# Routing work of a mixture-of-experts block in another order: slots of the second set before the first square, third tile's rows before the last two powers, last shared sums before the terms

**Trace summary.** How to read it: one execution, slowest core, us unless ns; L and a number is a source line. 1 busy time by engine, 2 the same in 40 slices (tenths; PEclk the granted TensorE clock), 3 DMA queues, 4 the chain that set the end, 5 groups by cost and what they waited for, 6 DMA issues and landing times.

```text
span 158.3 us, 3070 instructions
## 1 busy us (share of the span) xinstructions
PE 133.8 (85%) x1039; PEld 114.2 (72%) x1040; DVE 82.6 (52%) x218; ACT 74.1 (47%) x154; POOL 72.8 (46%) x125
## 2 busy tenths in 40 slices
PE   6978889999989999679989353699999999999950
PEld 2544868868858777369889152599999999998640
DVE  1779986977987954740880100513333343731724
ACT  3126645856837663452632100535555555554500
POOL 4494962202227663800067775355445454555400
PEclk9999999999999999999999955579999999999996
DMA  4843893693400001169573119812677100820052
GB/s 122 263 150 132 243 246 138 163 264 134 135 0 4 17 17 34 34 174 283 186 234 103 51 47 283 297 41 85 218 258 234 64 33 16 274 79 21 0 166 83
DMA packets 15246, 21.08 MB, mean 133 GB/s; under 512 B 1890, under 2 KB 11238, under 8 KB 15232
## 3 DMA queue, kind: packets, MB, share of 16 engines
q1 hardware_dynamic: 13184, 18.28, 38.6%
q0 software_dynamic: 1472, 2.14, 4.1%
q10 hardware_dynamic: 576, 0.47, 0.9%
HBM read 16.20 MB, written 5.60 MB: 138 GB/s over the span
## 4 chain that ended last, share of the span: by engine, by line
PE 66%; another core or an unknown queue 8%; DVE 7%; ACT 7%; DMA 4%; issue 4%; POOL 3%; POOLq 0%; ACTq 0%; DVEq 0%
PE ps L1240 16%; PE ps L1227 15%; PE ps L1078 10%; PE ps L1062 6%; PE ps L974 4%; PE ps L1050 4%; ACT p_area L574 3%; PE ps L1044 3%; PE ps L1183 2%; DMA g_area<-y_dram 2%; PE ps L1212 2%; DMA y_dram<-x_area,g_area 1%; POOL slots_dram L529 1%; DVE x L941 1%
## 5 line engine op out<-in xcount | busy, mean ns | idle before, releaser
L910 DVE TENSOR_TENSOR hid<-n_area 128x512 f32<-128x512 f32 x38 | 26.3, 692 | 50.5 <-ACT n_area L640 32.8
L543 POOL DMA_INDIRECT y_dram<-x_area,g_area x30 | 30.2, 1006 | 25.8 <-ACT x_area L656 18.8
L640 ACT ACTIVATE n_area<-ps 128x512 f32<-128x512 f32 x38 | 22.7, 597 | 26.3 <-PE ps L1227 16.5
L529 POOL DMA_INDIRECT slots_dram<-rows,slot x16 | 16.2, 1012 | 18.0 <-DVE rows L826 12.4
L1240 PE MATMUL ps<-w,hid 128*128 128x128 f32 x128 | 19.0, 296 | 5.5 <-issue 3.7
L1240 PEld LDWEIGHTS ps<-w,hid 128*128 128x128 f32 x128 | 17.2, 209 | 6.1 <-issue 3.9
L1227 PE MATMUL ps<-v_area,p_area 128*128 128x128 f32 x112 | 17.3, 294 | 3.3 <-issue 3.3
L1078 PE MATMUL ps<-v_area,p_area 128*128 128x72 f32 x160 | 19.0, 273 | 0.0
L1078 PEld LDWEIGHTS ps<-v_area,p_area 128*128 128x128 f32 x160 | 18.6, 192 | 0.0
L1227 PEld LDWEIGHTS ps<-v_area,p_area 128*128 128x128 f32 x112 | 15.5, 209 | 4.0 <-issue 4.0
L1227 PE MATMUL ps<-v_area,w 128*128 128x128 f32 x128 | 17.3, 277 | 0.7 <-issue 0.7
(11 more groups left out here) (149 smaller groups left out, 171.8 us busy)
## 6 DMA issues: line engine op xcount, KB each, us to landing
p_area<-w_all SPq DMA_DIRECT2D x14, 512.0 KB, 3.8
w<-w_all SPq DMA_DIRECT2D x9, 512.0 KB, 3.8
g_area<-slots_dram SPq DMA_DIRECT2D x7, 264.0 KB, 4.0
slots_dram<-empty SPq DMA_DIRECT2D x1, 1122.0 KB, 8.4
slots_dram<-empty SPq DMA_DIRECT2D x1, 858.0 KB, 8.1
x_area<-x SPq DMA_DIRECT2D x2, 256.0 KB, 3.3
y_dram<-x_area,g_area POOLq DMA_INDIRECT x30
g_area<-y_dram SPq DMA_DIRECT2D x2, 192.0 KB
```

The costliest lines, as they stand in the source:

```text
L529: pool.indirect_dma_start(out=slots_dram, out_offset=bass.IndirectOffsetOnAxis(ap=slot[:, k, q:q + 1], axis=0), in_=rows[:, q, k, :], in_o ...
L543: pool.indirect_dma_start(out=y_dram, out_offset=bass.IndirectOffsetOnAxis(ap=xg[:, i, ID:ID + 1].bitcast(U32), axis=0), in_=y_sb[:, i % Y ...
L640: act.activation(r[:, u % RSLOTS, :], ps[:, UP_BANK[u % UPBANKS], :], ACT.Relu).then_inc(relu_done, 1)
L910: dve.tensor_tensor(hid[:, u % HSLOTS, :], r[:, u % RSLOTS, :], r[:, u % RSLOTS, :], ALU.mult)\
```

**Starting point.**

| what | value |
|---|---|
| median of 3 runs | 160.96 us (160.74 to 161.11) |
| the profiled execution, its own time | 160.37 us |
| its span | 158.3 us |
| PE busy | 133.8 us (85%) |
| PEld busy | 114.2 us (72%) |
| DVE busy | 82.6 us (52%) |
| ACT busy | 74.1 us (47%) |
| POOL busy | 72.8 us (46%) |
| mean granted TensorE clock | 0.949 |

**Task.**

```python
x = x + cross_attention(ctx, ctx, layernorm(x), mask, Wv, Wk, Wq, Wo, bo)
flat = layernorm(x).reshape(T, D)                      # T = 1024, D = 128
probs = softmax(flat @ router_w.T)                     # 8 experts
topk_p, topk_i = top_k(probs, 2)
combine = zeros(T, E).at[t, topk_i].add(topk_p / topk_p.sum(-1))
mlp = lambda x, fc, proj: square(relu(x @ fc.T)) @ proj.T     # 128 -> 512 -> 128
out = sum(mlp(flat, w_fc[e], w_proj[e]) * combine[:, e] for e in range(E))
out = x + out + mlp(flat, shared_fc, shared_proj)
```

**Change tried.** On GpSimd the rows of tile 2 are sent ahead of the powers of tiles 6 and 7. On ScalarE the exponentials of the second set's gaps are taken before the first group is read. On VectorE the whole slot computation of the second set comes ahead of the square of the first expert tile, and the last two tiles' shared sums are added ahead of the terms of tiles 3 to 5. On TensorE two more matmuls on zeros stand ahead of the last transpose, and the second set's ranks come one shared block earlier.

```diff
             send_rows(0, 1)
+            send_rows(0, 2)
             root_inverse2(split + 3)
-            send_rows(0, 2)
             root_inverse2(split + 4)
...
             copy_rows(NT - 1)
+            gap_exps(1)
             read_group(0)
             for i in range(NTILE):
                 relu(block_of(i))
-                if i == 1:
-                    gap_exps(1)
...
-            square(block_of(0))
             read_ranks(1)
             count_extra(1)
             place_extra()
             slots_by_expert()
             assign()
             weigh(1)
+            square(block_of(0))
             square(block_of(1))
...
             add_shared(TB, half, NTILE + 2)
+            add_shared(half, NT, NTILE + 3)
             add_terms(1, SETS[0][1], half, 2)
-            add_shared(half, NT, NTILE + 3)
             add_terms(1, half, NT, 3)
...
             up_shared(0, 3, FT)
+            keep_warm(2, PROB_BANK)
             transpose_xn2(NT - 1)
             keep_warm(2, PROB_BANK)
             logits(NT - 1)
-            down_shared(0, 2)
+            down_shared(0, 1)
             ranks(1)
-            down_shared(2, 3)
+            down_shared(1, 2)
             transpose_group(0)
-            down_shared(3, FT)
+            down_shared(2, FT)
```

**After the run.** New time over old: 0.9706, so faster.

The changed kernel takes 156.9 us (median of 10, 155.7 to 157.45) against 161.12 us before (median of 10, 160.74 to 162.54), a ratio of 0.9706 with a 95% interval of 0.9667 to 0.9746. The profiled executions took 160.37 and 156.03 us, their spans 158.3 and 154.0 us.

What follows compares the result with a forecast made beforehand. Routing hand-offs between about 62 and 101 us and VectorE's end were taken to bound it; path terms together 2.4 us (158.6 us), or stall 5.3 plus end 0.4 us (155.2 us); predicted 156.0 us, 8 in 10 between 153.3 and 159.2.

Steps and rivals of the forecast that it cites:

- The power of tile 7: GpSimd, first set: with the row send before it moved into idle time, norm, transpose and shared blocks come about 0.9 us earlier.
- The added warm-up matmuls: TensorE: the added matmuls fall into its idle time and cost nothing.
- The wait of 1.11 us before the second down matmuls: TensorE: its 1.11 us wait for the next square, held up by VectorE's slot work, goes.
- The shared sum at the end: VectorE at the kernel's end: the shared add of 0.42 us leaves the path into idle time.
- The stall: ScalarE and TensorE, about 87 to 100 us: ends some 5.3 us earlier if it ends with GpSimd's indirect DMA traffic.
- the forecast's two cases: Stall ends with the indirect DMAs, 155.2 us, or keeps its instruction-list place and length, 158.6 us; leaned to the former.
- the first case: Stall ends with the indirect DMA traffic, some 5.3 us earlier; with 0.4 us at the end, about 155.2 us.
- fixed to a place in the instruction lists: Stall keeps its place in the lists and its length; only 2.4 us gained, 158.6 us; no separate chance given.
- the case that collisions lengthen the stall: Earlier sends and gathers collide with weight loads, stall 4 us longer, 162.5 us; chance of any slower result 0.08.

**Why the prediction held, and which of its terms did not.**

**Main cause.** The kernel is faster because GpSimd's long unbroken series of indirect DMAs starts earlier and is shorter, and with it a stall of the engines that work on the experts. Ten row sends of the second set and the first scatters of expert results follow each other every 1.3 us or so. From some 4 to 6 us into that series ScalarE stands still, from some 6 to 9 us into it TensorE advances instruction by instruction, VectorE waits for ScalarE, and they go on about 2 us after the series ends. The slots were computed 4.6 us earlier, so the sends start at 75.39 us instead of 80.02; the series has 12 DMAs instead of 14 and ends at 90.44 instead of 97.66 us, and the stall ends at 92.7 instead of 100.0 us. With only the slot computation and its exponentials put back behind the first square the series had 15 DMAs and the kernel took 160.57 us, which cannot be told from before (ratio 0.9971, interval 0.9926 to 1.0016). With the first scatter held back until three tiles were weighed the series had 10 and the kernel took 154.3 us. With a memset of 0.63 us behind each send the stall vanished from where it had been, 82 to 93 us, and came back in the next unbroken series.

| kernel | DMAs in the series | series, us | ScalarE goes on, us | after its end, us | time, us |
|---|---|---|---|---|---|
| before | 14 | 80.02 to 97.66 | 100.04 | 2.4 | 161.12 |
| the change | 12 | 75.39 to 90.44 | 92.72 | 2.3 | 156.9 |
| slots put back | 15 | 80.18 to 99.54 | 101.56 | 2.0 | 160.57 |
| tile 2's rows put back | 11, and one more 0.92 us later | 74.68 to 88.43 | 91.79 | 3.4 | 155.65 |
| first scatter held back | 10 | 75.64 to 88.07 | 89.91 | 1.8 | 154.3 |
| gaps between the sends (one run) | 11 | 94.77 to 108.95 | 110.51 | 1.6 | 155.99 |

As far as the times can be told apart (the kernel before took 160.84 us beside the later ones), they go with the length of the series and not with where it lies: with the gaps the stall ended some 18 us later than after the change, and the one run took 155.99 us. So the earlier start seems to have paid because fewer weighed tiles were then waiting to lengthen the series. The kernel with the first scatter held back bears that out, with a series that started no earlier (75.64 us) and was two DMAs shorter; a series moved forward at the same length was not run.

**The sum of the 4.3 us between the two spans.** The first down matmuls of the expert tiles start 0.50 us later than before (77.36 against 76.86 us). From there to the end of the last ones TensorE took 68.56 us before (76.86 to 145.42) and 64.11 after (77.36 to 141.47), 4.45 us less. Of these 1.11 us are the removed wait; the other 3.34 us, the remainder, are put down to the stall with the slow clock around it. TensorE's idle time from 82 to 103 us accounts for 1.96 us of them (6.35 us instead of 8.31), which leaves some 1.4 us to the clock, by subtraction. The end, from there to the last instruction, is 12.57 us instead of 12.92, 0.35 us less. Minus 0.50 plus 1.11 plus 3.34 plus 0.35 is 4.30 us.

**The power of tile 7, forecast to come 0.9 us earlier: wrong, it came later.** The forecast took the send for the only thing in front of it and the idle time that it moved into for free. The power starts 0.35 us later, at 66.48 us, since the move put four sends in a row (57.66 to 62.51 us), and after them VectorE took up the reciprocal of the last attention tile only at 63.44 us instead of 62.30. With the sends two and two again it started at 62.04 us, and the kernel took 155.65 us. The reciprocal waits for TensorE; whether the matmuls, their signal or VectorE came late is not shown. The term was 0.9 us gained in the forecast; measured, the power came 0.35 us later and the first down matmuls of the expert tiles 0.50 us. The forecast had already seen the long stall run beside unbroken sends, and did not apply that to this smaller series.

**The added warm-up matmuls, forecast free: right.** Behind them TensorE still waited 0.81 us for ScalarE's row, at 68.75 us.

**The wait of 1.11 us before the second down matmuls: right.** It is gone, the group follows on the work before it at 79.14 us.

**The shared sum at the end, 0.42 us forecast: right in kind, 0.35 us measured.** Both sums run while the loads are on their way, and the terms follow one another.

**The stall, forecast to end some 5.3 us earlier if it goes with the indirect DMAs, and to give back as much: the link to the DMAs was right, the two sizes were not.** The series started 4.63 us earlier, as the ranks were complete only 0.36 us earlier (71.13 instead of 71.49 us). The stall ended 7.3 us earlier, because the series was also shorter: behind the ten sends came two scatters instead of four, as ScalarE had weighed two tiles instead of four by then. But the time up to the end of the expert tiles' matmuls fell by 3.95 us (1.11 plus 3.34 less 0.50), not by 5.3, because the stall also begins earlier: at its end TensorE stood in the down matmuls of tile 3 instead of having done nearly all of the up matmuls of tile 8. That is five groups of eight matmuls less, an estimated 4.5 us at the 0.89 us that a group takes in the trace at full clock. A stall that is moved forward takes its work with it; what counted was how long it is. That 156.9 us lies near the 156.0 us forecast is in part luck: 156.0 us lay between the forecast's two cases, 155.2 us if the stall ends with the DMAs and 158.6 us if it does not, and the first case came about but was worth 1.7 us less than forecast.

**The rivals.** The stall is not fixed to a place in the instruction lists: it sat in tiles 5 and 3 after the change, in tiles 7, 5 and 8 before, and in none of these with gaps. It is not instruction loading: the queues of the kernel after between 78 and 94 us hold no row of kind instruction at all, and neither do those of the kernel before between 87 and 101 us:

```profile
## 3 DMA queue, kind: packets, MB, share of 16 engines
q1 hardware_dynamic: 2041, 1.36, 29.0%
q0 software_dynamic: 352, 0.71, 13.0%
```

The Trainium skill, "Runtime: NRT & Kernel Launch", section "Instruction fetch mechanics", says that engines refill their instructions in blocks of 16 KiB and that this is mostly hidden; the trace agrees in so far as one of its two instruction queues moved 8 packets with 0.13 MB in the whole run, about 16 KB each, none of them in this stall. The other moved 6 packets of about 8 KB, none in this stall either. It is not the gathers or the weight loads: from 81.5 to 89 us, the first part of the stall in the kernel after, no packet of either moved, only those of the queue of GpSimd's indirect DMAs:

```profile
q0 software_dynamic: 192, 0.41, 16.0%
```

And with the first scatter held back the stall ended 0.4 us after the gathers were first issued. What a series of indirect DMAs does to the other engines inside the chip is not shown by these runs, only that it came with one every 1.27 us and not with one every 1.9 us and a memset in between; the case that collisions lengthen the stall, forecast at 162.5 us, did not come about.

**What to carry to other kernels.**

Read idle time that no engine releases against what GpSimd does at that moment: here a long series of indirect DMAs without gaps cost the other engines more than any hand-off that the profile named. Keep such a series short, or leave gaps in it: holding back the first scatter until three tiles were weighed gave 154.3 us instead of 156.9. Starting it earlier helped here, where fewer scatters were then ready to lengthen it. Moving a send into idle time was not free, because it joined the send to another series.

**What the hardware showed that was not expected.**

Six indirect DMAs in pairs, with 2.0 and 3.5 us between the pairs (55.82 to 57.77 and 60.10 to 63.56 us), left no such trace in the kernel before; behind four in a row VectorE's next work came 1.1 us late. Six scatters in a row (91.54 to 99.48 us, with the first scatter held back) left TensorE busy 10.00 of the 10 us from 93 to 103, while ScalarE stood still for 1.59 us, with no engine as its releaser, until 99.50 us. Ten to fifteen in a row held ScalarE and TensorE up until 1.6 to 2.4 us after the series ended (3.4 us in the kernel where one more scatter came 0.92 us behind it). In the stall the DMA share of the kernel after was 0.17 from 82 to 88 us at 56 GB/s, so the DMA engines were mostly idle meanwhile, and in the one run with 0.63 us of other work on GpSimd behind each send there was no stall among the sends. TensorE's granted clock fell to 0.50 in the stall, and in the chain of waits its groups of eight matmuls, 0.89 us at full clock, took 1.71 and 1.58 us right behind it.
